# A decoder layer whose first layer norm moves into centred qkv weights, with w_down rounded on GpSimd

## The edit

x is transposed as loaded. Of the qkv weights, each row is multiplied by 256 and loses its own sum (`centre`), which is the layer norm's subtraction of the mean; the inverse deviation is applied to keys and values as they leave PSUM, and for queries inside the exponential's scale. w_down's magnitudes are limited on VectorE (`limit_down`) and its two rounding passes run on GpSimd. The maximum over the gate weights stands behind `query_key(0)`. The loads of the qkv weights and of the context come earlier, the transpose of w_proj stands between the energy matmuls, and the filing of down rows is split in two.

```diff
-    WARM_UP_START, WARM_UP_LAST, WARM_UP_END = 8, 3, 1
+    WARM_UP_START, WARM_UP_LAST, WARM_UP_END = 5, 3, 1
...
 load_x(sp, 0, 0, 2, x_in[0])
+sp.dma_start(wqkv_sb[:, :, :], w_qkv.rearrange("(t p) i -> p t i", p=P)).then_inc(wqkv_in, 16)
 load_x(sp, 0, 2, SEQ, x_in[1])
-sp.dma_start(wqkv_sb[:, :, :], w_qkv.rearrange("(t p) i -> p t i", p=P)).then_inc(wqkv_in, 16)
...
 # GpSimd
-            normalise(0)
+            inverse_deviation_1(0)
             gp.wait_ge(w_scale_ready, 1)
             for t in range(KC):
...
-            normalise(1)
+            gp.wait_ge(wd_limited, 1)
+            gp.wait_ge(wd_over_scale, KC)
+            gp.tensor_tensor(wd_val, wd_big, wd_val, ALU.add).then_inc(wd_summed, 1)
+            gp.wait_ge(wd_summed, 1)
+            gp.tensor_tensor(qwd[:, :, 0:FF], wd_big, wd_val, ALU.subtract).then_inc(qwd_ready, 1)
+            inverse_deviation_1(1)
...
             inverse_deviation_2(0, 0)
+            file_down_rows((0, 1))
             inverse_deviation_2(0, 1)
-            file_down_rows((0, 1, 2, 3))
+            file_down_rows((2, 3))
...
 # TensorE
-            pe.wait_ge(wqkv_in, 16)
+            inputs_T(0, (6, 7), 0)
             for c in range(KC):
                 for r in range(QKV // P):
+                    if c == 0:
+                        pe.wait_ge(wqkv_centred, r + 1)
                     last = pe.transpose(bank[4 + c][:, r * P:(r + 1) * P], wqkv_sb[:, r, c * P:(c + 1) * P], ident[:, :])
                 last.then_inc(wT_ps, 1)
-            norm_T(0, (6, 7), 0)
-            norm_T(0, (6, 7), 1)
+            inputs_T(0, (6, 7), 1)
             pe.wait_ge(wT_out, 2)
             for s in range(SEQ):
                 qkv(0, s)
...
 # ScalarE
+            def centre():
+                act.wait_ge(wqkv_summed, 1)
+                for r in range(QKV // P):
+                    act.activation(wqkv_sb[:, r, :], wqkv_sb[:, r, :], ACT.Identity, bias=wqkv_negsum[:, r:r + 1],
+                                   scale=float(HID)).then_inc(wqkv_centred, 1)
...
-            normalise(0)
-            for u in range(2):
-                pair_out(z1T, 0, u, (6, 7), z1T_ps, z1T_out)
-
-            act.wait_ge(w_scale_ready, 1)
-            for t in range(KC):
+            def down_over_scale(t):
+                act.wait_ge(w_scale_ready, 1)
                 i = WT + t
                 magnitude(wd_big[:, t, :], wd_sb[:, t, :], w_inv_big[:, i:i + 1]).then_inc(wd_scaled, 1)
+            centre()
+            pair_out(xT, 0, 0, (6, 7), xT_ps, xT_out)
+            queries_keys_values_T(0)
+            queries_keys_values_T(1)
+            pair_out(xT, 0, 1, (6, 7), xT_ps, xT_out)
             keys_values(0, 0)
             keys_values(0, 1)
-            normalise(1)
+            down_over_scale(0)
             keys_values(0, 2)
+            down_over_scale(1)
             keys_values(0, 3)
...
 # VectorE
+            def query_key_value_sums():
+                dve.wait_ge(wqkv_in, 16)
+                v.tensor_reduce(wqkv_negsum[:, :], wqkv_sb[:, :, :], AX.X, ALU.add, negate=True).then_inc(wqkv_summed, 1)
+
             def statistics(h):
                 for n in range(h * SEQ, (h + 1) * SEQ):
                     if n % 2 == 0:
                         dve.wait_ge(x_in[2 if h else n // 2], 16)
+                    if n == 2:
+                        query_key_value_sums()
                     last = v.bn_stats(stats[:, n, :], x_sb[:, n, :])
...
-                statistics(1)
-                gate_up_maxima(0).then_inc(dve_step, 1)
-                steps[0] += 1
+
+            def limit_down():
                 dve.wait_ge(wd_scaled, KC)
-                round_fp8(qwd[:, :, 0:FF], wd_val, wd_big, w_round, wd_over_scale, KC)
...
+                v.tensor_scalar(wd_big, wd_big, M_LEAST, None, ALU.max).then_inc(wd_limited, 1)
...
             statistics(0)
-            down_weights()
+            down_scales()
+            statistics(1)
+            limit_down()
             query_key(0)
+            gate_up_maxima(0)
             step(gate_up_maxima(1))
             weight_scales(0, WT)
             probabilities(0)
```

More of the change, by code:

```diff
@@ L67, in decoder_layer_kernel @@
         x2_sb = x1_sb
[L68 to L71, removed]
+        dev_sb = sb("dev_sb", [P, NT, HID])
+        xT = sb("xT", [P, KC, NT * P])
+        x1T = xT
         ctx_sb = sb("ctx_sb", [P, SEQ * CTXT, CD])
@@ L96, in decoder_layer_kernel @@
         sc_inv = sb("sc_inv", [P, HALVES, QS, HEADS])
-        attT = z1_sb[:, :, :].rearrange("p n i -> p (n i)").rearrange(
+        attT = dev_sb[:, :, :].rearrange("p n i -> p (n i)").rearrange(
             "p (h c t) -> p h c t", h=HALVES, c=KC)
@@ L103, in decoder_layer_kernel @@
         squares = sb("squares", [P, NT, HID], BF16)
+        q_scale = sb("q_scale", [P, NT])
         veps = sb("veps", [P, 3, NT])
@@ L106, in decoder_layer_kernel @@
         neg_half = sb("neg_half", [P, SEQ])
-        neg_mean = sb("neg_mean", [P, NT])
+        wqkv_negsum = sb("wqkv_negsum", [P, QKV // P])
         z_negstep = sb("z_negstep", [P, NT])
-        shift = sb("shift", [P, NT])
         fp8_div = sb("fp8_div", [P, 2])
@@ L125, in decoder_layer_kernel @@
         w_big = sb("w_big", [P, WT, HID], BF16)
-        wd_big = w_big[:, 0:FT, :].rearrange("p t i -> p (t i)")[:, 0:KC * FF].rearrange("p (t i) -> p t i", t=KC)
-        wd_val = sb("wd_val", [P, KC, FF])[:, :, :]
         qgu = sb("qgu", [P, WT, HID], BF16)
@@ L148, in decoder_layer_kernel @@
         t_big = sb("t_big", [P, 2, FF], BF16)
+        wd_val, wd_big = t_sb[:, :, :], t_big[:, :, :]
         t_max = sb("t_max", [P, NT])
@@ L214, in decoder_layer_kernel @@
         qwdT_stored, qwdT_in = sem("qwdT_stored"), sem("qwdT_in")
+        wd_limited, wd_summed, qwd_ready = sem("wd_limited"), sem("wd_summed"), sem("qwd_ready")
         gate_summed, z_summed = sem("gate_summed"), sem("z_summed")
@@ L220, in decoder_layer_kernel @@
                              "y_ready"))
-        ln1_step, rstd1_ready, shift1_ready, veps2_ready, veps3_ready, rstd2_ready, rstd3_ready = (
-            sem(n) for n in ("ln1_step", "rstd1_ready", "shift1_ready", "veps2_ready", "veps3_ready", "rstd2_ready", "rstd3_ready"))
+        veps1_ready, rstd1_ready, veps2_ready, veps3_ready, rstd2_ready, rstd3_ready = (
+            sem(n) for n in ("veps1_ready", "rstd1_ready", "veps2_ready", "veps3_ready", "rstd2_ready", "rstd3_ready"))
         var_ready = [sem("var2_ready"), sem("var3_ready")]
         sc_masked, sg_scaled, o_scale_ready = (sem(n) for n in ("sc_masked", "sg_scaled", "o_scale_ready"))
-        z1_ready = [sem("z1_first3"), sem("z1_last")]
-        z_part, dev_ready = sem("z_part"), sem("dev_ready")
-        (wT_ps, ctxT_ps, z1T_ps, qkT_ps, qkv_ps, energy_ps, qwT_ps, attT_ps, proj_ps,
+        q_scale_ready = sem("q_scale_ready")
+        wqkv_summed, wqkv_centred, dev_ready = sem("wqkv_summed"), sem("wqkv_centred"), sem("dev_ready")
+        (wT_ps, ctxT_ps, xT_ps, qkT_ps, qkv_ps, energy_ps, qwT_ps, attT_ps, proj_ps,
          x1T_ps, w_row_ps, xm_ps, probsT_ps, qxT_ps, gate_ps, up_ps, qtT_ps, down_ps) = (
-            sem(n) for n in ("wT_ps", "ctxT_ps", "z1T_ps", "qkT_ps", "qkv_ps", "energy_ps",
+            sem(n) for n in ("wT_ps", "ctxT_ps", "xT_ps", "qkT_ps", "qkv_ps", "energy_ps",
                              "qwT_ps", "attT_ps", "proj_ps", "x1T_ps", "w_row_ps", "xm_ps", "probsT_ps",
                              "qxT_ps", "gate_ps", "up_ps", "qtT_ps", "down_ps"))
-        (wT_out, ctxT_out, z1T_out, qkT_out, kv_out, xexp_done, exp_done, w_val_ready,
+        (wT_out, ctxT_out, xT_out, qkT_out, kv_out, xexp_done, exp_done, w_val_ready,
          w_big_ready, qwT_out, attT_out, x1T_out, w_row_out, z_val_ready, z_big_ready, qxT_out, silu_done,
          t_val_ready, t_big_ready, qtT_out, probsT_out, pv0_ready, x1_out, wd_scaled) = (
-            sem(n) for n in ("wT_out", "ctxT_out", "z1T_out", "qkT_out", "kv_out", "xexp_done",
+            sem(n) for n in ("wT_out", "ctxT_out", "xT_out", "qkT_out", "kv_out", "xexp_done",
                              "exp_done", "w_val_ready", "w_big_ready", "qwT_out",
@@ L276, in _ @@
             load_x(sp, 1, 0, SEQ, x_in[2])
+            sp.dma_start(wx_sb[:, 0, :], w_q).then_inc(wx_in, 16)
+            sp.dma_start(wx_sb[:, 1, :], w_k).then_inc(wx_in, 16)
+            sp.dma_start(bx_sb[:, 0:1], b_q.rearrange("(p w) -> p w", w=1)).then_inc(wx_in, 16)
+            sp.dma_start(bx_sb[:, 1:2], b_k.rearrange("(p w) -> p w", w=1)).then_inc(wx_in, 16)
+            sp.dma_start(ctx_sb[:, :, :], ctx_feat.rearrange("s (t p) c -> p (s t) c", p=P)).then_inc(ctx_in, 16)
             whole = (FT - 1) * P
@@ L280, in _ @@
             sp.dma_start(wgu_sb[FLAST:P, FT - 1, :], w_up[0:UP_FIRST, :]).then_inc(wgu_in[0], 16)
[L281 to L285, removed]
             sp.dma_start(wproj_sb[:, :, :], w_proj.rearrange("(t p) i -> p t i", p=P)).then_inc(wproj_in, 16)
@@ L329, in _, with inverse_deviation_1 @@
```

(102 more changed lines are left out.)

## The program it belongs to

```python
x = x + attn(layernorm(x), weight_qkv, weight_proj)
x = x + xattn(layernorm(x), ctx, Wq, bq, Wk, bk)
x = x + ffn(layernorm(x), w_gate, w_up, w_down, up_idx, down_idx)

# layernorm: (x - mean) / sqrt(var + 1e-5)
# attn: qkv = x @ weight_qkv.T; 16 query heads, 4 key/value heads of 16; causal softmax over the 4 positions
# ffn, for each weight matrix W (one scale for each row):
w_scale = max(abs(W), axis=1) / 448
qw = fp8(W / w_scale)
```

## Where the time went without the edit

| | before |
|---|---|
| median of 3 runs | 115.13 us (114.99 to 115.33) |
| profiled execution, its own time | 115.28 us |
| span of the profile | 113.4 us |
| TensorE busy | 86.4 us (76%) |
| VectorE busy | 100.0 us (88%) |
| ScalarE busy | 80.8 us (71%) |
| GpSimd busy | 60.2 us (53%) |
| mean granted TensorE clock | 0.88 |

### Its profile

The page is one execution under the profiler, slowest core; times in us unless marked ns, Lnnn a source line. Parts: engine busy times, 40 slices in busy tenths (PEclk is TensorE's granted clock), DMA queues, the critical chain, the costliest instruction groups (busy, mean ns, idle before and its releaser), DMA issues.

```text
span 113.4 us, 1671 instructions
## 1 busy us (share of the span) xinstructions
PE 86.4 (76%) x505; PEld 63.5 (56%) x505; DVE 100.0 (88%) x193; ACT 80.8 (71%) x179; POOL 60.2 (53%) x89
## 2 busy tenths in 40 slices
PE   3935999999999998999949995191893396275970
PEld 3825757468996876889727782140541254133850
DVE  0459699999999999999986998999999999999961
ACT  3137967798199959969988888975584765947750
POOL 7056895005920994778886925505409717324040
PEclk9995589999999999999999999955579959975599
DMA  2999990000000004301002200000000110102004
GB/s 79 223 388 349 261 293 3 0 6 0 0 3 0 3 2 171 135 26 46 23 23 64 81 0 0 0 0 0 0 0 0 49 46 0 46 9 81 11 3 136
DMA packets 8403, 7.26 MB, mean 64 GB/s; under 512 B 1565, under 2 KB 7786, under 8 KB 8394
## 3 DMA queue, kind: packets, MB, share of 16 engines
q1 hardware_dynamic: 7466, 6.79, 19.3%
q0 software_dynamic: 192, 0.36, 1.0%
q10 hardware_dynamic: 736, 0.00, 0.4%
HBM read 5.74 MB, written 1.42 MB: 63 GB/s over the span
## 4 chain that ended last, share of the span: by engine, by line
PE 47%; DVE 29%; issue 8%; ACT 7%; DMA 4%; POOL 1%; SPq 0%; DVEq 0%; ACTq 0%; POOLq 0%
PE psum L482 9%; PE psum L519 6%; PE psum L567 5%; PE psum L507 5%; PE psum L495 4%; DMA x_sb<-in_x_dram 4%; PE psum L461 3%; PE psum L668 3%; PE psum L621 3%; PE psum L688 3%; DVE t_sb L1209 3%; DVE qt L1241 3%; DVE area L1232 2%; DVE x_sb L1188 2%; DVE x_sb L1164 2%
## 5 line engine op out<-in xcount | busy, mean ns | idle before, releaser
L428 POOL TENSOR_TENSOR area<-area,wsb_gu 128x704 f32<-128x704 f32 (+1 forms) x9 | 13.5, 1510 | 15.2 <-DVE qt L1241 7.8
L567 PE MATMUL psum<-qguT,qxT 128*128 128x352 bf16 x64 | 15.1, 377 | 0.9 <-DVE area L1199 0.6
L621 PE MATMUL psum<-qwdT,qtT 128*128 128x256 bf16 x48 | 8.2, 323 | 5.2 <-ACT qtT L786 5.2
L397 POOL TENSOR_SCALAR wgu_sb<-wgu_sb,w_inv 128x256 f32<-128x256 f32 x11 | 7.3, 684 | 8.3 <-ACT w_big L789 8.3
L482 PE MATMUL psum<-wqkvT,z1T 128*128 128x384 f32 (+1 forms) x32 | 11.0, 504 | 0.0
L606 PE MATMUL psum<-identb,qt 128*128 128x128 bf16 x48 | 5.1, 252 | 7.4 <-DVE qt L1241 7.4
L567 PEld LDWEIGHTS psum<-qguT,qxT 128*128 128x128 bf16 x64 | 6.8, 113 | 5.8 <-DVE area L1199 1.2
L433 POOL TENSOR_TENSOR x_sb<-o,x_sb 128x256 f32<-128x256 f32 x7 | 5.7, 826 | 8.0 <-DVE o L1250 5.6
L890 ACT ACTIVATE area<-area,z_scale 128x704 f32<-128x704 f32 (+1 forms) x9 | 7.2, 811 | 3.9 <-DVE area L1199 3.8
L789 ACT ACTIVATE t_big<-t_sb,t_inv 128x704 bf16<-128x704 f32 x8 | 7.0, 881 | 3.9 <-DVE t_inv L1226 3.5
L495 PE MATMUL psum<-ident,area 128*128 128x128 f32 x80 | 9.6, 278 | 0.0
(11 more groups left out here) (133 smaller groups left out, 245.0 us busy)
## 6 DMA issues: line engine op xcount, KB each, us to landing
out_dram<-x_sb SPq DMA_DIRECT2D x8, 128.0 KB, 1.7
wd_sb<-in_L_ffn_w_down_dram SPq DMA_DIRECT2D x2, 352.0 KB, 5.7
wsb_gu<-scale_rows SPq DMA_DIRECT2D x2, 352.0 KB, 3.8
wgu_sb<-in_L_ffn_w_gate_dram SPq DMA_DIRECT2D x1, 640.0 KB, 8.0
wgu_sb<-in_L_ffn_w_up_dram SPq DMA_DIRECT2D x1, 640.0 KB, 6.0
x_sb<-in_x_dram SPq DMA_DIRECT2D x2, 256.0 KB, 3.7
x_sb<-in_x_dram SPq DMA_DIRECT2D x1, 512.0 KB, 7.0
ctx_sb<-in_ctx_dram SPq DMA_DIRECT2D x1, 512.0 KB, 8.4
```

The source lines that it names most:

```text
L397: gp.tensor_scalar(wgu_sb[:, i, :], wgu_sb[:, i, :], w_inv[:, i:i + 1], 1.0, ALU.mult, ALU.mult).then_inc(w_val_ready, 1)
L428: gp.tensor_tensor(sg[:, n % 2, lo:hi], sg[:, n % 2, lo:hi], wsb_gu[:, 1, lo:hi], ALU.mult).then_inc(sg_scaled, 1)
L567: last = pe.matmul(bank[FFN_BANKS[a][k]][:, 0:FH], qxT[:, n, c, :], qguT[:, c, a, k * FH:(k + 1) * FH], start=(c == 0), stop=(c == KC - 1))
L621: last = pe.matmul(bank[b][:, 0:HID], qtT[:, n % 2, t, :], qwdT[:, t, :], start=(t == 0), stop=(t == FT - 1))
```

## Expected

The prediction took VectorE to bound the stage from 17.9 us: products 0.3 us later plus the 1.75 us gate maximum, about 2 us, taken as 1.8 with the rest, giving 116.9 us, range 114.6 to 118.2.

## On the chip

The edit cost 1.7% of the run time.

The changed kernel took 117.12 us (median of 4 runs, 117.0 to 118.3), the kernel before 115.23 us on the same chip. The ratio is 1.0169, with a 95% interval of 1.0113 to 1.0224: slower by about 1.9 us.

A forecast was written before the change was run, and what follows sets the result against it.

The forecast's parts named there:

- VectorE bounds the stretch: From 17.9 us VectorE is busy in nearly every slice to the end; work put behind the score products is paid in full.
- The gate maximum behind the products: On VectorE, the maximum over the gate weights moves from before the score products to behind them, costing 1.75 us.
- Products start 0.3 us later: Score products begin at about 18.2 instead of 17.88, since VectorE waits for ScalarE's second magnitude of w_down, then limits.
- The two prices that the forecast set for VectorE's new work: On VectorE, summing the qkv weights takes an estimated 0.9 us and limiting w_down's magnitudes 0.4 to 0.9 us.
- the early return of the clock: TensorE at full clock some 3 us earlier, products near 14.5, about 113.5 us in all; faster was given 0.2.
- Filing split: Splitting the filing of down rows may add some tenths of a us, and other waits may absorb as much.
- about -0.2 for the rest: Filing split and other waits: some tenths added, as much perhaps absorbed; about 2 us of loss was taken as 1.8.
- GpSimd's rounding off the path: GpSimd's rounding of w_down lies beside the score products, off VectorE's path; no cost was set for it.

## Afterwards

### Why the prediction was right, and where its sum was not

**The outcome and its cause.** The changed kernel took 117.12 us against 115.23, 1.7% slower; 116.9 had been forecast, with the direction right. The slowdown is two placements on VectorE's critical path, less a gain. The maximum over the gate weights now stands behind the score products (1.68 us), and two filings of down rows stand on GpSimd ahead of an inverse deviation that VectorE waits for (1.24 us); the score products start 1.11 us sooner. The sum, 1.81 us, is what the span grew by, 1.8 us. With both placements put back and the rest of the change kept, the kernel took 114.91 us against 115.42 (ratio 0.997); so the cause is those two placements, not the centred weights and not GpSimd's rounding.

**VectorE bounds the stretch: right.** The forecast said that VectorE is the bound from the products on, so that work behind them is paid in full. The first weighted values came 0.57 us later and the first cross-attention addition 0.56 us later: 20 us further on, the shift was untouched.

**The gate maximum behind the products, 1.75 us: right.** Both maxima behind the products took 3.14 us where the second alone took 1.48, and the stretch from products to weighted values grew by 1.68 us. What the forecast did not see is that the place in front was no longer free: the change also loads the gate weights after the context. With the maximum alone put back in front of the products, it waited until 15.39 us for the weights, and the weighted values came only 0.73 us sooner than in the changed kernel; with their load put back too, it ran from 12.63 us inside VectorE's idle time, and they came 1.18 us sooner. The filing split was still in both kernels; they took 116.45 us against 115.42 (ratio 1.008) and 115.76 against 115.31 (ratio 0.998).

**Products start 0.3 us later: wrong, they start 1.1 us sooner.** This is the step that failed. The forecast let the qkv matmuls start at 11.2 us and run mostly at half clock, as in the kernel before, so that the third keys-and-values copy would come at 16.6. They started at 10.69 and the copy came at 15.16: 4.47 us from the one to the other, where the kernel before took 5.44 (11.57 to 17.01). The granted clock was at its full level (2.4 GHz) from the start to 18 us and beyond. In the kernel before TensorE had been idle from 7.75 to 9.68 us and the clock was half from 9 to 15 us; in the changed one it was idle from 5.31 to 8.13 us, worked without a gap from there on, and the clock did not fall. But the early copy did not need that. In the kernel with both placements put back TensorE was idle for 3.16 us, the clock was at half (1.2 GHz) from 10 to 12 us, and the way from the first qkv matmul to the third copy still took only 4.25 us (10.88 to 15.13). There the clock was back at full level by 13 us, and what the half level up to 15 us cost the kernel before was not separated by a run. The forecast named the early return of the clock, but as the way to a faster kernel, with products at 14.5. They did not get there, though the copy that the first product reads had ended at 14.24 us: the limiting of w_down stands in front of the products, and VectorE sat idle for 3.81 us, since w_down's second magnitude on ScalarE stood behind the third copy. The two prices that the forecast set for VectorE's new work held: the sums took 0.95 us (0.9), the limiting 0.53 (0.4 to 0.9).

**Filing split, "some tenths" that other waits may absorb: wrong in size, 1.24 us.** Two filings cost GpSimd 1.23 and 1.39 us and 0.2 to 0.3 us of issue ahead of each, 3 us in all, and the second inverse deviation behind them had about 1.0 us of slack: in the kernel before it ended at 48.17 us and the third addition, which reads it, started at 49.20. VectorE waited 1.15 us. Put alone into the kernel before, the split made the same 1.15 us wait and took 116.78 us against 115.42; taken out of the changed kernel, it brought the ratio from 1.017 to 1.008 (116.57 us against 115.42). The Trainium skill (DMA: Bandwidth & Descriptors, section "SWDGE vs HWDGE vs iDMA") says that GpSimd's cores work out the descriptors of each DMA issued there. These rows fit that: each of the two filings keeps the engine busy for 1.2 to 1.4 us.

**The right number from two errors, by luck.** The forecast's terms were +0.3, +1.75 and about -0.2 for the rest. Measured: -1.1, +1.7 and +1.2. The two misses, -1.4 and +1.4 us, cancel. The range held because of that, and the forecast of the direction rested on the one term that was sized well.

**GpSimd's rounding off the path: right.** It took 2.89 and 2.88 us beside the products and their sums, where VectorE's two passes had taken 1.63 and 1.70. The Trainium skill (GPSIMD Engine Reference, section "Engine selection") puts GpSimd at about twice VectorE's time for elementwise work on two inputs; here it was 1.7 to 1.8 times. The kernel with both placements put back is not slower than before, so it costs nothing that shows.

**Open.** The kernel with the filing order, the place of the gate maximum and the gate load all put back was not run; from the marks of the kernel with the maximum and the load put back (products 0.78 us sooner than in the kernel before, weighted values 0.61) an estimate is 0.6 to 0.8 us under the kernel before. Nor was the limiting tried behind the first products, which by the copy that the first one reads could have started up to 2.5 us sooner (14.24 against 16.77). Of the 1.85 us by which the third copy came sooner, 0.88 is the earlier start of the matmuls; how much of the rest is the clock's stays open.

### What to carry to other kernels

When work is taken off the bounding engine, ask whether that engine's next stage can start sooner, and what it then waits for: here 3.3 us of rounding left VectorE and 3.8 us of idle time came in its place. Work that has a hole to go to needs its data there in time, so look at the order of the loads together with the order of the work. On an in-order helper engine, a short result that the bounding engine waits for goes ahead of long transfers that nobody needs yet; its slack is read from the row of the one that consumes it.

### What the runs showed that was not expected

The clock at the very end moves the time as much as one of these terms. From the start of the last feed-forward tile's product to the end of the span took 10.8 us in the kernel before (102.59 to 113.4) and 10.9 in the changed one, but 11.8 us in the profiled execution with both placements put back (102.17 to 114.0). The last stretch of the kernel before, and of that run (the granted clock is the third number from the end of the first line; the second line is TensorE's last twelve matmuls):

```profile
108.00:112.00 4.00, 1.96 (x18) 1.44 (x18) 2.24 (x6) 1.34 (x3) 1.45 (x2) 1.00 0.17 58
...
108.68 1.47 PE L621 MATMUL psum<-qwdT,qtT 128*128 128x256 bf16 x12
```

```profile
108.00:112.00 4.00, 2.88 (x18) 1.75 (x15) 1.83 (x5) 0.87 (x2) 1.45 (x2) 0.55 0.14 49
...
108.28 2.60 PE L618 MATMUL psum<-qwdT,qtT 128*128 128x256 bf16 x12
```

The granted clock is 1.00 in the one and 0.55 in the other; with 18 matmul records in each, TensorE is busy for 2.88 instead of 1.96 us. In the 4 us before that the one had been at 0.57 and the other at 1.00. In all seven traces these last matmuls took either 1.47 us (four, with 10.8 to 10.9 us from the last tile's product to the end) or 2.49 to 2.60 us (three, with 11.7 to 11.8). So a profile's span can differ by 1 us with no difference in the work, and the marks on VectorE's timeline are the better measure of a shift in the middle.
